# Graph-attention masks from sign bits instead of compares, with the four blocks of a slot shared two and two

**Profile.** How to read it: one execution, slowest core, us unless ns; L and a number is a source line. 1 busy time by engine, 2 the same in 40 slices (tenths; PEclk the granted TensorE clock), 3 DMA queues, 4 the chain that set the end, 5 groups by cost and what they waited for, 6 DMA issues and landing times.

```text
span 370.7 us, 6222 instructions; the slowest of 8 cores (364.6 to 370.7 us)
## 1 busy us (share of the span) xinstructions
PE 348.9 (94%) x2190; PEld 287.6 (78%) x2190; DVE 312.8 (84%) x543; ACT 260.3 (70%) x487; POOL 134.9 (36%) x115
## 2 busy tenths in 40 slices
PE   7999999959999799999799899999999999999993
PEld 7996789948989678885554778888888888888882
DVE  3887289998999998898868799969899998989852
ACT  1734277977889899997168378948786868778730
POOL 1441122799997899999121910000000000000000
PEclk9988999998999989998968999999999999999999
DMA  7975200000001007730581779968999999999201
GB/s 190 294 114 31 44 3 0 2 0 16 20 15 27 14 18 200 203 110 0 155 297 60 269 267 318 342 256 285 306 314 318 310 327 320 309 317 312 116 2 64
DMA packets 18135, 60.80 MB, mean 164 GB/s; under 512 B 4257, under 2 KB 6321, under 8 KB 18098
## 3 DMA queue, kind: packets, MB, share of 16 engines
q1 hardware_dynamic: 15986, 59.81, 50.7%
q0 software_dynamic: 2112, 0.52, 2.5%
HBM read 61.36 MB, written 0.54 MB: 167 GB/s over the span
## 4 chain that ended last, share of the span: by engine, by line
PE 62%; DVE 16%; POOL 12%; issue 5%; DMA 2%; ACT 1%; DVEq 0%; POOLq 0%
PE bank L1322 12%; PE bank L1324 11%; PE bank L1323 11%; POOL mask L1065 10%; PE bank L1632 4%; PE bank L1382 3%; PE bank L1600 2%; DVE mask L627 2%; POOL uv L1072 2%; DVE uvf L579 2%; PE bank L1491 2%; DVE uvr L602 2%; DVE oh L788 2%; DMA w_raw<-ffn_w 2%; PE bank L1356 2%
## 5 line engine op out<-in xcount | busy, mean ns | idle before, releaser
L1065 POOL TENSOR_SCALAR mask<-s_bc,s_neg 128x256 uint8<-128x256 f32 x64 | 89.1, 1411 | 5.0 <-PE bank L1382 4.9
L680 DVE TENSOR_TENSOR up_lo<-w_raw,up_hi 128x1024 fp32r<-128x1024 f32 x62 | 77.0, 1243 | 6.4 <-ACT up_hi L1144 6.2
L1128 ACT ACTIVATE mask<-s_bc,s_big 128x256 fp8e5<-128x256 f32 x170 | 71.3, 498 | 5.3 <-PE bank L1382 5.3
L1144 ACT CAST up_hi<-w_raw 128x1024 fp32r<-128x1024 f32 x64 | 67.7, 1058 | 7.9 <-PE bank L1324 4.2
L1382 PE MATMUL bank<-uv,mask 128*128 128x198 bf16 x512 | 56.2, 256 | 7.2 <-DVE mask L627 4.7
L1382 PEld LDWEIGHTS bank<-uv,mask 128*128 128x128 fp8e5 x512 | 46.6, 100 | 19.4 <-issue 7.3
L1322 PE MATMUL bank<-up_hi,Xe_hi 128*128 128x512 f32 x128 | 51.2, 400 | 1.8 <-DVE Xe_lo L795 1.8
L1324 PE MATMUL bank<-up_hi,Xe_lo 128*128 128x512 f32 x128 | 50.3, 393 | 0.0
L1323 PE MATMUL bank<-up_lo,Xe_hi 128*128 128x512 f32 x128 | 50.3, 393 | 0.0
L1145 ACT CAST dn_hi<-w_raw 128x512 fp32r<-128x512 f32 x64 | 40.1, 627 | 0.0
L683 DVE TENSOR_TENSOR dn_lo<-w_raw,dn_hi 128x512 fp32r<-128x512 f32 x56 | 38.2, 683 | 0.0
(11 more groups left out here) (203 smaller groups left out, 696.1 us busy)
## 6 DMA issues: line engine op xcount, KB each, us to landing
w_raw<-ffn_w SPq DMA_DIRECT2D x64, 768.0 KB, 6.8
xall<-x SPq DMA_DIRECT2D x4, 512.0 KB, 7.0
xall<-x SPq DMA_DIRECT2D x2, 1024.0 KB, 15.4
s_bc<-s_rows SPq DMA_DIRECT2D x16, 128.0 KB, 3.3
w_seqT<-W_seqT SPq DMA_DIRECT2D x1, 1024.0 KB, 10.4
w_out<-W_out SPq DMA_DIRECT2D x1, 1024.0 KB
adj<-adjT POOLq DMA_DIRECT2D x4, 128.0 KB, 6.9
acc<-x SPq DMA_DIRECT2D x1, 512.0 KB
```

The costliest lines, as they stand in the source:

```text
L680: nc.vector.tensor_tensor(ul, raw_at(u)[:, 0:WUP], uh.bitcast(F32), ALU.subtract).then_inc(up_lo_ok, 1)
L1065: nc.gpsimd.tensor_scalar(mask[:, n % RING, k, :].bitcast(U8), s1_bc[:, h % S1_RING, :], s2_neg[:, BJ * b + k, h:h + 1], float(ONE8), ALU. ...
L1128: last = nc.scalar.activation(mask[:, n % RING, k, :], s1_bc[:, h % S1_RING, :], ACT.Relu, scale=BIG, bias=s2_big[:, BJ * b + k, h:h + 1], ...
L1144: nc.scalar.copy(uh, raw_at(u)[:, 0:WUP]).then_inc(up_hi_ok, 1)
```

**Timings so far.**

- time, median of 3: 372.46 us (372.03 to 372.52)
- the profiled execution: its time, its span: 372.4 us, 370.7 us
- spans of the eight cores: 364.6 to 370.7 us
- TensorE matmul busy: 348.9 us (94%)
- VectorE busy: 312.8 us (84%)
- ScalarE busy: 260.3 us (70%)
- GpSimd busy: 134.9 us (36%)
- GpSimd compares, L1065, 64: 89.1 us
- ScalarE relus, L1128, 170: mean 498 ns
- VectorE ands, L627, 64: 31.3 us, mean 499 ns

**Task.**

```python
seq = (x @ W_seq).reshape(N, H, DH)                  # N 2048, H 16, DH 32
score1 = jnp.einsum('nhd,d->hn', seq, a1)
score2 = jnp.einsum('nhd,d->hn', seq, a2)
scores = score1[:, :, None] + score2[:, None, :]
scores = jax.nn.leaky_relu(scores, negative_slope=0.2)
scores = scores + (1.0 - adj)[None, :, :] * MASK_VAL   # MASK_VAL -65500
attn = jax.nn.softmax(scores, axis=-1)
hidden = jnp.einsum('hij,jhd->ihd', attn, seq).reshape(N, D_IN)
hidden = jax.nn.elu(hidden @ W_out + b_out)
...
h1 = jnp.einsum('bsd,ehd->bseh', x, W1)              # experts, E 8
h2 = jnp.einsum('bsd,ehd->bseh', x, W2)
expert_out = jnp.einsum('bseh,edh->bsed', jax.nn.silu(h1) * h2, W3)
```

**Modification.** ScalarE writes blocks 0 and 1 of each slot as the negated sum, -(score1 + score2), in the 8-bit float; GpSimd writes blocks 2 and 3 as 2^60 x the sum in unsigned bytes. The highest bit of a byte then says whether the sum is positive. VectorE shifts all four blocks right by one, as 32-bit words, and ands them with an adjacency whose bytes are 0 or 0x40, which is 2.0 in the 8-bit float. For that the adjacency is shifted left by one and masked once, ahead of the attention. VectorE writes no block by itself any more.

```diff
--- before.py
+++ after.py
@@ -42,7 +42,8 @@
 PIECES = ((0, 2), (2, 4), (4, 6), (6, 8), (8, 12), (12, 16))
 EPS = 1e-5
 BIG = float(2 ** 60)
-ONE8 = 0x3C
+TWO8 = 0x40
+BYTES = 0x01010101
 
 Q = DH + 1
 Q2 = 2 * Q
@@ -57,9 +58,8 @@
 NB = NT // BJ
 SLOTS = NB * H
 RING = 7
-UNITS_MADE = 40
-ON_ACT = (3, 3, 3, 2)
-ON_ACT_LAST = (3, 2)
+BP = 2
+BA = BJ - BP
 AV_SLOTS = 57
 S1_RING = 3
 LEAD = 6
@@ -293,14 +293,14 @@
         deg_ready = sem("deg_ready")
         empty_ready = sem("empty_ready")
         adj_ok = sem("adj_ok")
-        relu_ready = sem("relu_ready")
-        cmp_ready = sem("cmp_ready")
+        sign_act = sem("sign_act")
         mask_ready = sem("mask_ready")
         batch_done = sem("batch_done")
         sums_free = sem("sums_free")
         av_ready = sem("av_ready")
         av_free = sem("av_free")
-        cmp_pool = sem("cmp_pool")
+        sign_pool = sem("sign_pool")
+        adj_two = sem("adj_two")
         comb = sem("comb")
         hid_ok = sem("hid_ok")
 
@@ -375,8 +375,6 @@
         REST = {at + 1: n for at, n in MAKE.items()}
         HI_AT = {at + 1 + LEAD - 2: n for at, n in MAKE.items()}
         MID_AT = {at + 1 + LEAD: n for at, n in MAKE.items()}
-        CMP = [BJ - (ON_ACT[n % 4] if n < UNITS_MADE else ON_ACT_LAST[n % 2]) for n in range(SLOTS)]
-        OWN = [n for n in range(SLOTS) if CMP[n] > 1]
         HID_T = {46: 0, 48: 1, 62: 2}
         HID_KEEP = {52: 0, 54: 1}
         PROJECT = {56: 0, 58: 1}
@@ -557,10 +555,12 @@
             def fix_adj():
 
                 dve.wait_ge(deg_ready, 1)
-                nc.vector.tensor_scalar(empty[:], bank[4][:, 0:R], 0.0, float(ONE8), ALU.is_equal, ALU.mult).then_inc(empty_ready, 1)
+                nc.vector.tensor_scalar(empty[:], bank[4][:, 0:R], 0.0, float(TWO8), ALU.is_equal, ALU.mult).then_inc(empty_ready, 1)
+                nc.vector.tensor_scalar(V32(adj[:]), V32(adj[:]), 1, TWO8 * BYTES, ALU.logical_shift_left, ALU.bitwise_and).then_inc(adj_two, 1)
                 nc.vector.scalar_tensor_tensor(wg_c[:], bank[4][:, R:R + E].unsqueeze(1).broadcast_to([P, KT, E]), -1.0 / D,
                                                wg[:], ALU.mult, ALU.add).then_inc(wg_ok, 1)
                 dve.wait_ge(empty_ready, 1)
+                dve.wait_ge(adj_two, 1)
                 nc.vector.tensor_tensor(V32(adj[:]), V32(adj[:]), V32(empty[:]).unsqueeze(1).broadcast_to([P, NT, R // 4]),
                                         ALU.bitwise_or).then_inc(adj_ok, 1)
 
@@ -611,20 +611,12 @@
 
             def masks(n):
 
-                h, b = n // NB, n % NB
-                others = BJ
-                if CMP[n] > 1:
-                    others = BJ - 1
-                    if n >= RING:
-                        dve.wait_ge(batch_done, n - RING + 1)
-                    dve.wait_ge(s1_in[h % S1_RING], 16 * (h // S1_RING + 1))
-                    nc.vector.scalar_tensor_tensor(mask[:, n % RING, others, :].bitcast(U8), s1_bc[:, h % S1_RING, :],
-                                                   s2_neg[:, BJ * b + others, h:h + 1], adj[:, BJ * b + others, :].bitcast(U8),
-                                                   ALU.is_gt, ALU.mult).then_inc(cmp_ready, 1)
-                dve.wait_ge(relu_ready, n + 1)
-                dve.wait_ge(cmp_pool, n + 1)
-                m = V32(mask[:, n % RING, 0:others])
-                nc.vector.tensor_tensor(m, m, V32(adj[:, BJ * b:BJ * b + others, :]), ALU.bitwise_and).then_inc(mask_ready, 1)
+                b = n % NB
+                dve.wait_ge(sign_act, n + 1)
+                dve.wait_ge(sign_pool, n + 1)
+                m = V32(mask[:, n % RING])
+                nc.vector.scalar_tensor_tensor(m, m, 1, V32(adj[:, BJ * b:BJ * (b + 1), :]),
+                                               ALU.logical_shift_right, ALU.bitwise_and).then_inc(mask_ready, 1)
 
             def take_sums(h):
 
@@ -1054,17 +1046,17 @@
                 pool.dma_start(adj[:, js, :], adj_v[:, js, :]).then_inc(adj_in, 16)
             power(1, 4, 12)
             power(2, 12, 16)
-            def own_block(n):
+            def signs(n):
 
                 h, b = n // NB, n % NB
-                k = BJ - CMP[n]
                 if b == 0:
                     pool.wait_ge(s1_in[h % S1_RING], 16 * (h // S1_RING + 1))
                 if n >= RING:
                     pool.wait_ge(batch_done, n - RING + 1)
-                nc.gpsimd.tensor_scalar(mask[:, n % RING, k, :].bitcast(U8), s1_bc[:, h % S1_RING, :],
-                                        s2_neg[:, BJ * b + k, h:h + 1], float(ONE8),
-                                        ALU.is_gt, ALU.mult).then_inc(cmp_pool, 1)
+                for k in range(BA, BJ):
+                    last = nc.gpsimd.tensor_scalar(mask[:, n % RING, k, :].bitcast(U8), s1_bc[:, h % S1_RING, :], BIG,
+                                                   s2_big[:, BJ * b + k, h:h + 1], ALU.mult, ALU.add)
+                last.then_inc(sign_pool, 1)
 
             for n in range(UPH):
                 ts, hs = unit(n)
@@ -1072,9 +1064,9 @@
                 nc.gpsimd.tensor_tensor(part(2, ts, hs), uvr[:, n % 2], cut_off(uvr[:, n % 2]),
                                         ALU.subtract).then_inc(low_ready, 1)
                 if n >= POOL_LEAD:
-                    own_block(n - POOL_LEAD)
+                    signs(n - POOL_LEAD)
             for n in range(UPH - POOL_LEAD, SLOTS):
-                own_block(n)
+                signs(n)
 
             def split_lo(u):
 
@@ -1117,17 +1109,17 @@
                 act.wait_ge(rest_ready, n + 1)
                 nc.scalar.copy(part(1, ts, hs), cut_off(uvr[:, n % 2])).then_inc(mid_ready, 1)
 
-            def relus(n):
+            def signs(n):
 
                 h, b = n // NB, n % NB
                 if b == 0:
                     act.wait_ge(s1_in[h % S1_RING], 16 * (h // S1_RING + 1))
                 if n >= RING:
                     act.wait_ge(batch_done, n - RING + 1)
-                for k in range(BJ - CMP[n]):
-                    last = nc.scalar.activation(mask[:, n % RING, k, :], s1_bc[:, h % S1_RING, :], ACT.Relu, scale=BIG,
-                                                bias=s2_big[:, BJ * b + k, h:h + 1], saturate=False)
-                last.then_inc(relu_ready, 1)
+                for k in range(BA):
+                    last = nc.scalar.activation(mask[:, n % RING, k, :], s1_bc[:, h % S1_RING, :], ACT.Identity, scale=-1.0,
+                                                bias=s2_neg[:, BJ * b + k, h:h + 1], saturate=False)
+                last.then_inc(sign_act, 1)
 
             def keep_hidT(g):
                 act.wait_ge(hidT_raw, g + 1)
@@ -1271,9 +1263,9 @@
                         act.wait_ge(den_rest_ok, s + 1)
                         nc.scalar.copy(den_at(s, 1), upper(den[:, s])).then_inc(den_mid_ok, 1)
                 if n < LEAD:
-                    relus(n)
+                    signs(n)
             for n in range(LEAD, SLOTS):
-                relus(n)
+                signs(n)
                 if n in HI_AT:
                     uv_hi(HI_AT[n])
                 if n in MID_AT:
@@ -1374,8 +1366,6 @@
                 if b == 0 and h >= 2:
                     pe.wait_ge(sums_free, h - 1)
                 pe.wait_ge(mask_ready, n + 1)
-                if n in OWN:
-                    pe.wait_ge(cmp_ready, OWN.index(n) + 1)
                 for k in range(BJ):
                     j = BJ * b + k
                     for t in range(RT):
```

**Forecast.** GpSimd was to set the attention stage's end: 128 blocks at 0.9 us, 115 us against 89 busy and about 5 idle, 21 us more, less some 3 us behind it, gave 390 us, with a range of 366 to 426 us.

**Effect.** The kernel now needs 2.5% more time.

The changed kernel takes 381.98 us (381.85 to 383.41, 4 runs) beside 372.4 us before (372.03 to 372.52, 4 runs): 1.0246 times as long, with a 95% interval of 1.0204 to 1.0289. The profiled execution has a span of 380.3 us on its slowest core, 377.1 on its fastest; before it was 370.7 and 364.6.

A forecast was written before the change was run, and what follows sets the result against it.

The forecast's parts named there:

- the price of a block: GpSimd in the attention stage: one multiply-and-add of 256 elements at 0.9 us, 128 making 115 us against 89 busy before.
- the mix: GpSimd among the other engines' work: 0.9 us a block taken there, above a lower estimate of 0.79 us.
- 3 us given back behind the stage by freer engines: Expert stage behind attention: may give some 3 us back, because ScalarE and VectorE are freer.
- What ScalarE was to save: ScalarE in the attention stage: 42 of its 170 blocks taken away, 42 x 0.495 = 21 us.
- What VectorE was to pay and save: VectorE masks: 22 compares saved, about 10 us; about 2 us back for longer ands, perhaps 1 to 4 for the shift.
- the doubt of 1 to 4 us: VectorE's and with shift: perhaps 1 to 4 us more if it costs what the compare cost rather than 0.41 us.
- The rewrite of the adjacency: New shift over the whole adjacency: near 1.2 us, paid once.
- 155 us of GpSimd time: GpSimd in the attention stage at the full 1.21 us a block: 155 us, kernel near 425 us.
- the 6 to 8 us saved on VectorE: Attention stage: VectorE's saving shortens the stage if GpSimd's blocks run at 0.6 us, giving about 367 us.
- The strongest way to the other side: Attention stage: GpSimd at 0.6 us a block needs 77 us, VectorE's saving counts, about 367 us; faster by over 0.2%: 0.38.

**Why the prediction was right, and where a term was off.**

The forecast was slower, 390 us, because GpSimd would become the engine that ends the attention stage. It came out slower, at 381.98 us against 372.4, and for that reason.

- **The main cause, shown:** GpSimd writes two blocks of each slot of four instead of one, and its unbroken run of 122 blocks ends at 184.3 us where the last block had ended at 172.8. With GpSimd's share cut from 128 blocks to 96, by 32 moved to ScalarE, and nothing else changed, the kernel took 365.9 us, 16 less, and GpSimd's last block ended at 167.7 us. With GpSimd's instruction made dearer (a compare, 1234 ns in the mean instead of 730), the kernel took 433.4 us: 51.4 more, as much as GpSimd's busy and idle time grew (104.3 to 155.7 us).
- **The step that was mis-sized:** the price of a block. The forecast took 0.9 us, 115 us for 128 blocks. It is 0.73 us in the mean and 0.81 with the step to the next block, 104.3 us in all. That gives 10.2 us more than the 94.1 of the kernel before, where the forecast had 21.
- **What was luck in it:** the 0.9 us was 0.79, half of GpSimd's one-operation add over 512 elements, and 0.11 for the mix. Neither part was near. A block by itself takes 0.478 us, so the 0.79 was no floor; instructions of VectorE beside it add 0.25 us in the mean, and the step to the next block 0.085. Two errors that went against each other left the sum only 0.09 us a block too high.
- **The term that wasn't there:** 3 us given back behind the stage by freer engines. From the last mask matmul to the end there were 190.3 us before and 190.0 after. The freed time of ScalarE went into waits for the ring of masks (19.3 us), and VectorE, held up by GpSimd to the last slot, still let TensorE wait 2.24 us for the last head's closing work. Where GpSimd was not full there was such a gain: 186.2 to 186.6 us on all eight cores with the 32 blocks moved, and with the cheaper GpSimd instruction alone, against 187.6 to 191.5 before.
- **What ScalarE was to save:** the forecast counted 42 blocks of 0.495 us, 21 us. Its mask time fell by 13.9 (71.3 to 57.4), since the spans of two instructions in a row overlap and busy time counts the overlap once: it is not the plain sum of the spans (170 x 0.498 would be 84.7). It was no term of the 390 us.
- **What VectorE was to pay and save:** its compares went, and shift-and-and cost 444 ns at the median against 411, so the doubt of 1 to 4 us was settled near 2 (64 x 0.033). The rewrite of the adjacency took 0.68 us and not 1.2. None of it mattered, since VectorE waited 19.6 us for GpSimd.
- **Two figures at the edges that do not add up:** with 155 us of GpSimd time the forecast gave 425 us, but its own sum gives 430 (372 + 61 - 3). The kernel with compares in both GpSimd blocks measured just that case: 155.7 us and 433.4 us, above the 426 at which the range ended. And the 6 to 8 us saved on VectorE are 4 to 7 by the forecast's own terms (10 less 2 less 1 to 4); its busy time fell by 5.8.
- **The strongest way to the other side** had a block at 0.6 us and 367 us in all. Late in the stage (137 to 173 us) the block did cost 0.61 us, with the step 0.69; early (82 to 137 us) 0.83. VectorE's instructions beside it are the reason. On the slowest core blocks with none beside them, or only ones that read PSUM, took 478 to 481 ns (42 of 128), and the 21 beside the subtractions for the value factors 1448 in the mean: those 21 are 20 of the 32 us that 128 blocks took beyond 0.478 each. With one memory input instead of two in VectorE's mask instruction, which also made it shorter (310 ns instead of 444), a GpSimd block fell from 0.61 to 0.54 us late and from 0.83 to 0.79 early, GpSimd's last block ended 6.4 us sooner, and the kernel took 374.8 us. The Trainium skill, "GPSIMD Engine Reference", section 1 "Specifications", says that GpSimd shares its memory interfaces with VectorE and contends with VectorE's instructions that have two inputs from SBUF or are in a 2-port perf mode. The traces agree for the two inputs; the one-input form slowed a block as well (562 ns beside it), and no run here shows in which mode it ran.

The half of the change that is good stayed hidden by the split. The cheaper GpSimd instruction alone, put into the kernel before with its blocks left as they were, took 366.5 us (ratio 0.9826, interval 0.9767 to 0.9886). The changed kernel with one and two blocks on GpSimd in turn, which has the sign bits and the 2.0 adjacency, took 365.9; the intervals overlap, so nothing is shown for the sign bits by themselves. With one block on GpSimd and three on ScalarE the changed kernel took 370.0 us, and ScalarE was full (18.00 of 18 us, twice, from 137 to 173 us).

**What to carry to other kernels.**

When work is dealt to several engines that fill the same slot, price each engine's part of a slot in the busiest stretch, with the step between two instructions and the contention in it, and deal in fractions of a slot (here one and two blocks in turn) rather than in whole blocks. An engine without waits in its timeline is full even where its busy share is 88% (15.86 of 18 us). When a change puts a cheaper instruction and a new split together, time the instruction alone first: here it was worth 6 us, and the split of two and two took that and 10 us more.

**What the runs showed of the hardware.**

- On GpSimd, multiply and add over 128 x 256 fp32 into bytes took 478 ns at the least, and compare and multiply with the same shapes 1133 to 1136. One add over 128 x 512 fp32 into fp32 took 1564 to 1584. So neither the count of operations nor that of elements gives the price: the form has to be measured. The Trainium skill, "GPSIMD Engine Reference", section 3.1, has about 1.8 cycles an element at 1.2 GHz in the best case; an estimate from that page is 0.38 us for 256 elements before any dispatch. The 478 ns of the multiply and add stand 0.1 us above it; the 1564 ns for 512 elements are twice the 0.77 us that the same figure would make, and here the measurement decides.
- Multiply-and-add blocks back to back on GpSimd have 0.085 us between them that counts neither as busy nor as a wait: 98.01 us for 122 is 0.80 each, with a mean of 0.72. Compares have no such step: 147.18 us for 122 is 1.21 each.
- VectorE's instructions slow GpSimd's, and some of GpSimd's slow VectorE's. In the changed kernel, beside the subtractions for the value factors, a GpSimd block took 1448 ns in the mean instead of 478, and beside VectorE instructions that read PSUM 478 to 484 (192 blocks over eight cores). The 128x1024 subtraction itself took 1.23 us on VectorE with GpSimd idle and 1.26 in the mean beside multiply-and-add blocks, but 1.82 beside GpSimd's own two-input subtraction.
- The changed kernel with one and two blocks on GpSimd in turn gained 7 us on the kernel before in the spans of the slowest cores (363.6 and 370.7), but its last mask matmul started only 3.0 us sooner (177.4 and 180.4). The other 4 us lie behind it and are of two kinds. Some 2.3 us are waits: from the last mask matmul to the end it took 186.2 to 186.6 us on every core, and the kernel before 188.5 to 188.9 on its cores 1, 2, 3 and 6, at the same granted clock of 1.00 in that stretch. On core 1 TensorE waited 2.36 us for VectorE's closing work on the last head, where the other kernel has no such wait. The rest, 1.6 us (190.3 and 188.7), goes with TensorE's clock on the slowest core: from 182 to 186 us TensorE was busy for 0.89 us there, and from 186 to 190 it was granted 0.50, the level of 1.2 GHz (0.67 from 182 to 190 and 0.75 from 190 to 200); 12 matmuls of 128 x 512 took 840 ns in the mean, and 606 in the other kernel, granted 1.00, and on cores 1, 2, 3 and 6. Why the clock fell on some cores and not on core 1 was not found. Ahead of that stretch TensorE was busy for 96.6 of 100 us in the one and 97.5 in the other. The loss of the changed kernel isn't of this kind: its slowest core had the same 839 ns, and its five cores with 606 took 377.1 to 380.1 us, all longer than any core before.
